# Two transformer blocks on 8 cores: GpSimd's ternary weight steps start no earlier than slot 3's first exponential, and every instruction order comes from other priorities

**Trace summary.** How to read it: one execution, slowest core, us unless ns; L and a number is a source line. 1 busy time by engine, 2 the same in 40 slices (tenths; PEclk the granted TensorE clock), 3 DMA queues, 4 the chain that set the end, 5 groups by cost and what they waited for, 6 DMA issues and landing times.

```text
span 215.9 us, 6765 instructions; the slowest of 8 cores (213.8 to 215.9 us)
## 1 busy us (share of the span) xinstructions
PE 195.9 (91%) x2525; PEld 122.4 (57%) x2525; DVE 169.1 (78%) x574; ACT 127.5 (59%) x262; POOL 81.9 (38%) x136
## 2 busy tenths in 40 slices
PE   7987999999999997999998999989876999999782
PEld 2564557665655764676574446556544656766371
DVE  0489998999979999988977899999730999941572
ACT  2233374647673576557466468565577668799720
POOL 8810031532798945534643044314331110022061
PEclk9999999999999999999999999999999999999998
DMA  5980003334910000241251330000044000000001
GB/s 147 256 122 12 6 17 95 86 77 132 197 11 2 0 5 2 58 118 28 77 123 49 92 77 5 1 5 3 2 112 93 6 1 5 7 1 3 3 12 36
DMA packets 17519, 11.24 MB, mean 52 GB/s; under 512 B 7109, under 2 KB 16069, under 8 KB 17477
## 3 DMA queue, kind: packets, MB, share of 16 engines
q1 hardware_dynamic: 17424, 10.64, 20.6%
q0 software_dynamic: 64, 0.18, 0.6%
HBM read 6.90 MB, written 2.23 MB: 42 GB/s over the span
## 4 chain that ended last, share of the span: by engine, by line
PE 55%; DVE 18%; issue 10%; ACT 7%; SPq 5%; DMA 3%; POOL 0%; DVEq 0%; POOLq 0%; ACTq 0%
PE ps_acc L1037 11%; PE ps_s L1045 8%; PE ps_st L1122 5%; DVE scratch L1598 5%; PE ps_acc L1030 5%; ACT probs L1161 4%; PE ps_st L1048 4%; PE ps_s L1048 3%; PE ps_st L1054 2%; SPq L853 2%; DMA QZ<-mrow_b 2%; PE ps_st L1045 2%; DVE mx L1601 1%; PE ps_s L1080 1%; PE ps_pt L913 1%
## 5 line engine op out<-in xcount | busy, mean ns | idle before, releaser
L1161 ACT ACTIVATE probs<-ps_st 128x512 f32<-128x512 f32 x152 | 84.7, 595 | 35.1 <-PE ps_st L1122 19.1
L1598 DVE CUSTOM_DVE_ANT_0 scratch<-ps_s,causal 128x256 bf16<-128x256 f32 (+3 forms) x128 | 63.3, 516 | 6.5 <-PE ps_s L1045 4.6
L1305 POOL TENSOR_SCALAR_AFFINE_SELECT probs<-probs 128x512 f32<-128x512 f32 (+1 forms) x40 | 21.7, 548 | 74.1 <-ACT probs L1161 73.7
L1601 DVE TENSOR_REDUCE mx<-ps_s 128x1 f32<-128x512 f32 x64 | 43.7, 682 | 7.3 <-PE ps_s L1048 7.2
L1045 PE MATMUL ps_s<-KT,queries 96*128 96x512 f32 (+2 forms) x96 | 32.9, 406 | 1.5 <-DVE mx L1601 1.1
L1122 PE MATMUL ps_st<-queries,KT 98*128 98x512 f32 x72 | 27.6, 435 | 0.0
L1030 PE MATMUL ps_acc<-probs,V 128*9 128x128 f32 x576 | 22.2, 273 | 2.5 <-ACT probs L1161 2.3
L1045 PEld LDWEIGHTS ps_s<-KT,queries 96*128 96x128 f32 x96 | 16.7, 189 | 10.5 <-DVE mx L1598 3.9
L1037 PE MATMUL ps_acc<-probs,V 128*32 128x256 f32 (+1 forms) x320 | 22.1, 366 | 0.2 <-issue 0.2
L1048 PE MATMUL ps_st<-QZ,KF 103*32 103x256 bf16 x448 | 20.5, 273 | 1.3 <-ACT probs L1161 0.5
L1037 PE MATMUL ps_acc<-probs,ones 128*32 128x256 f32 (+1 forms) x320 | 21.4, 358 | 0.0
(11 more groups left out here) (168 smaller groups left out, 301.6 us busy)
## 6 DMA issues: line engine op xcount, KB each, us to landing
queries<-QHL SPq DMA_DIRECT2D x24, 64.0 KB, 2.1
rope<-rope_in SPq DMA_DIRECT2D x4, 256.0 KB, 6.6
keys<-kq SPq DMA_DIRECT2D x8, 128.0 KB, 2.0
KF<-keys SPq DMA_DIRECT2D x4, 256.0 KB
packB<-packB_in SPq DMA_DIRECT2D x1, 963.0 KB, 7.7
xT<-xT_in SPq DMA_DIRECT2D x2, 256.0 KB, 5.4
xr<-xr_in SPq DMA_DIRECT2D x1, 512.0 KB, 13.8
packB<-packB_in SPq DMA_DIRECT2D x2, 256.0 KB, 3.1
```

Of the source, the lines that this page charges most:

```text
L1161: act.activation(probs[:, e % PROBS_RING, :], ps_st[e % ST_RING][:, :], ACT.Exp, scale=SCALE[GROUPS[E_STEPS[e][0]][0]]).then_inc(st_free, 1)
L1305: return pool.affine_select(out=view, in_=view, compare_op=ALU.is_ge, fill=0.0, base=0, pattern=[[0, heads], [1, P]], channel_multiplier=-1)
L1598: dve.tensor_tensor_reduce(out=scratch[:, m % 2, 0:w], in0=src, in1=(causal0, causal1)[l][:, 512 - w:512], scale=1.0, scalar=LOWEST, op0=A ...
L1601: dve.reduce_max(dst, src, axis=AX.X).then_inc(s_free, 1)
```

**Timings so far.**

| | us |
|---|---|
| median of 3 runs | 218.94 |
| the three runs | 217.32, 218.94, 219.88 |
| the profiled execution | 217.77 |
| its span on the slowest core | 215.9 |
| spans of the 8 cores | 213.8 to 215.9 |
| granted TensorE clock, each core | 0.996 to 0.998 |

**Task.**

```python
x = L0_attn_x
x = _layernorm(x + _L0_attn_ref(x, ...))   # 8 heads of 128, 2 KV heads with latent 32, causal softmax
x = _layernorm(x + _L0_ffn_ref(x, rhs))    # rows and rhs quantised to int8, 128 x 128 product
x = _layernorm(x + _L1_attn_ref(x, ...))   # 16 heads of 8, rope, causal softmax
x = _layernorm(x + _L1_ffn_ref(x, ...))    # 128 -> 512 -> 128

def _ternary(w):                           # in the last sublayer, for W1 and W2
    scale = jnp.maximum(jnp.mean(jnp.abs(w)), 1e-08)
    w_t = jnp.clip(jnp.round(w / scale), -1.0, 1.0)
    return w + jax.lax.stop_gradient(w_t - w)
h = jnp.einsum('bsd,fd->bsf', x, _ternary(W1)) + b1
h = jax.nn.gelu(h, approximate=False)
out = jnp.einsum('bsf,df->bsd', h, _ternary(W2)) + b2
```

**Change tried.** A need is added to each ternary step: besides the round that makes the scale ("SUM"), exponential 120, the first of group 11 (slot 3 of the second block), has to be done when the step is placed. It is a need of the order-making function only; no wait on a semaphore is added. Both tables of priorities are replaced throughout; the instructions themselves, their tiles and their number stay the same.

```diff
-        "Q": lambda: [r("WQ", arg)], ..., "SUM": lambda: [p("abs")], "ternary": lambda: [r("SUM")],
+        "Q": lambda: [r("WQ", arg)], ..., "SUM": lambda: [p("abs")], "ternary": lambda: [r("SUM"), (("exp", FIRST_E[-1]), 0)],
...
 BONUS = {
-    "WQ": 12000, "K": -4300, "QD": 290000, "Q": -203200, "V": -732000, "WVO": -1528400, "KA": -4700, "KB": -48300, "QS": -434100, "QC": -18800,
...
-    "RHS": -442800, "RSB": 130700, "abs": -144300, "SUM": 119100, "ternary": -2900,
+    "WQ": -87000, "K": 408400, "QD": 654800, "Q": -842600, "V": -869800, "WVO": -1935700, "KA": 243400, "KB": 34900, "KW": -110900, "QS": -710100,
...
+    "RHS": -1422900, "RSB": 67800, "abs": -14000, "SUM": -67700,
 }

 EARLY = {
-    "WQ 0": 68300, "K (0, 0)": -16500, "QD (0, 0, 0)": -92700, ...
...
+    "WQ 0": 13100, "K (0, 0)": 291200, "QD (0, 0, 0)": -58200, ...
...
```

More of the change, by code:

```diff
@@ L307, in needs_of @@
     return {
-        "Q": lambda: [r("WQ", arg)], "QD": lambda: [r("WQ", arg[0])], "RHS": lambda: [p("rhs")], "SUM": lambda: [p("abs")], "ternary": lambda: [r("SUM")],
+        "Q": lambda: [r("WQ", arg)], "QD": lambda: [r("WQ", arg[0])], "RHS": lambda: [p("rhs")], "SUM": lambda: [p("abs")], "ternary": lambda: [r("SUM"), (("exp", FIRST_E[-1]), 0)],
         "abs": lambda: [moved("W", 1)] + [moved("Q", (g, j)) for g in range(KV0) for j in range(REP)],
@@ L505 @@
 BONUS = {
[4 rows of a table removed]
-    "take_end": 64300, "H": 7800, "O": -135300, "exp": 88600, "values": -114500, "max": -5300, "split": 1936000, "X": 352200, "rhs": -46900,
-    "RHS": -442800, "RSB": 130700, "abs": -144300, "SUM": 119100, "ternary": -2900,
[4 rows of a table added]
+    "norm4": 136700, "take_end": 1400, "O": -103200, "exp": -54600, "values": -348900, "max": 16600, "split": 1197300, "X": 441400, "rhs": 306500,
+    "RHS": -1422900, "RSB": 67800, "abs": -14000, "SUM": -67700,
 }
 EARLY = {
[88 rows of a table removed]
[87 rows of a table added]
 }
```

**Effect.** The kernel now needs 1.6% more time.

The kernel after takes 223.01 us (median; 220.18 to 224.22) against 217.89 us before (217.09 to 219.88). The ratio is 1.016, with a 95% interval of 1.011 to 1.022: slower by 1.6%, and outside the range that was given. The profiled execution took 222.51 us.

The account below looks back on a forecast made before the run. TensorE was taken to bound the kernel where the ternary steps ran (60 to 80 us). The terms -0.3 + 0.2 - 1.0 made about -1.1 us, to 217.8 us, between 214.8 and 221.0.

Parts of the forecast that it names:

- The gain from the stretch 60 to 80 us: Taking the ternary steps out of 60 to 80 us returns at most TensorE's 0.32 us idle, plus a little; -0.3 us.
- The room for the steps in slot 3: Behind slot 3's first exponential, 177.5 to 200.94 us: 23.5 us of room, 11 to 16 us fit, 4 to 8 left.
- its price: In slot 3, a mask queues behind one ternary instruction, at most 1.58 us; expected cost 0.2 us.
- The new order as a gain of 1.0 us: New order of all engines acts on TensorE's idle time, 3.0 us in 160 to 180 us; minus 1.0 us expected.
- The other side: TensorE starved 3 us more in the second block's attention, or last ternary step ending after 201 us: 221.5 us.

**Why the prediction was wrong.**

**The main cause.** The change made the kernel 1.6% slower because TensorE now waits twice in the second block's attention, 1.07 us for a mask and up to 1.8 us for a transfer of row maxima, and on part of the cores its clock falls there from 2.4 to 1.2 GHz. With 13 matmuls on zeros put into those waits and two shorter ones beside them, nothing else changed, every core kept its full clock and the kernel took 1.010 times the kernel before (1.006 to 1.013) in place of 1.016 (1.011 to 1.022), although it had some 2.8 us more to do (an estimate: 13 at 0.22 us). It takes both waits: with the mask alone put ahead, no core fell at the first, but all 8 fell at the second and the ratio was 1.019. Cores of the changed kernel that kept the clock took 215.5 us in the median, 0.6 us more than the 214.9 us of the kernel before; the slowest core of an execution took 219.9 us in the median against 215.8 us. Of these 4.1 us some 3 to 3.5 us are the clock, by estimate: with the 13 matmuls the slowest core took 218.3 us and the cores at full clock 1.4 us more than without, which makes 3.0 us, and 4.1 less the 0.6 us makes 3.5 us.

**The gain from the stretch 60 to 80 us: right.** It was said that taking the ternary steps out of it returns next to nothing, as TensorE is busy for 19.68 of 20 us there. It was busy for 19.9 us afterwards, and GpSimd was busy for 9.3 us less.

**The room for the steps in slot 3: right, but not its price.** They ended in time, at 195.7 us on core 5, and no mask on the end's path was held up. (The room that was left by the prediction's own numbers is 4 to 9 us, not 4 to 8.) The price was put at 0.2 us, for a mask behind a ternary instruction, and it was 1.5 to 2 us. With the ternary steps alone moved late in the kernel before, it took 2.0 us more (219.69 against 217.67 us; the cores at full clock 1.5 us more), and with them left out of a variant of the kernel after (the mask put ahead, three steps of TensorE reordered), 2.0 us less. What was overlooked are VectorE's writes of the split maxima: two short instructions with two inputs in SBUF, 0.16 us each, took 0.71 and 1.06 us while a ternary instruction ran on GpSimd, and they stand ahead of the transfer that slot 3's exponentials wait for. In the kernel after they took 0.60 and 0.96 us. The reductions beside them, with one input, kept their 0.15 us. The Trainium skill, "SBUF — State Buffer", section "Who interferes with whom", says that the port pair shared by the two engines is an exclusive lock, and that a VectorE instruction with two SBUF inputs contends with a GpSimd instruction that reads SBUF: the trace agrees, as both writes ended within 0.02 us of the ternary instruction's end.

**The new order as a gain of 1.0 us: wrong, and the step that failed.** The prediction summed up TensorE's idle time (3.0 us in 160 to 180 us) as something that an order can win or lose one for one. At full clock that was not far off: late ternary steps cost 1.5 to 2 us and the cores at full clock took only 0.6 us more than before, so by difference the rest of the order wins about 1 us. That gain was not measured by itself. But a wait of 1.07 us for a mask and one of 1.33 us for a transfer left core 3 at 220.7 us, 5 us above the cores at full clock, because some 14 us of work behind them ran at half clock: the same sixteen matmuls took 1.04 in place of 0.62 us. The prediction took the clock of 0.996 to 0.998 for given. The Trainium skill, "TensorE: Matmul & The Clock Gate", section "A second HAM failure mode: psum-queue depth-cycling", tells of a kernel whose TensorE idles briefly and often between groups of matmuls, so that its clock goes back and forth between the two levels; the trace agrees, with no single wait longer than 1.8 us ahead of a fall in this kernel.

**Why the second wait differs from core to core.** It was the other half of what was overlooked. TensorE's code comes in packets of 16 KB. The new order makes 48 matmuls more of the same work, which moves the code against the packets, and in the changed kernel one of them fell into the transfer of the maxima on four cores: 4.4 to 5.0 us in place of 3.7 us from the transpose to the first exponential. With 149 waits on a semaphore already set put into TensorE's stream, which moved the packet, all 8 cores took 3.7 us. That alone did not make the kernel faster (1.015 times the kernel before): the wait for the mask stayed, and the cores at full clock took 1.5 us more. With 122 such waits put into the kernel before, five of its cores took 4.0 to 5.2 us, all five lost clock there, and it became 1.4% slower; part of that is the added waits, as the cores at full clock took 1.8 us more, and two falls at 131 us and one at 169 us are not at this transfer. The Trainium skill, "Runtime: NRT & Kernel Launch", section "Instruction fetch mechanics", states that code is refilled in blocks of 16 KiB, 256 instructions, over a DMA queue of the engine's own; the traces agree, with packets of 16 KB that come 255 to 258 TensorE records apart in the mean.

**The other side** was named: TensorE starved by 3 us in the second block's attention, 221.5 us. The place is right and the time is close, but that is in part luck: core 3's TensorE stood idle for 21.1 us of its span against 20.0 us before, 1 us more and not 3, and the rest was lost at half clock. Nothing in it said that waits of a microsecond would be multiplied.

**The base.** The forecast of 217.8 us was 0.5% below a base of 218.94 us, the median of three executions. Six, these three among them, gave 217.89 us, so a time of 217.8 us would have been no gain.

**What stays open.** Why cores with the same waits keep or lose the clock isn't settled: core 7 after had a wait of 1.25 us and kept it, and in the variant without ternary instructions a core fell behind one of 0.33 us. Why the packet of code falls into the transfer on four cores and comes 6 us behind the transpose on the other four, in the same program, isn't known. With the mask put ahead and the packet moved, the kernel took 1.0085 times the kernel before, 218.3 to 218.9 us where every core kept its clock; the added waits cost some of that, and how much was not measured by itself. A load of 16 KB made the way from transpose to use 0.3 to 1.8 us longer; one of the three issues on SyncE then took 1.3 to 1.8 us in place of 0.6 us on the four cores of the kernel after, but why is not shown.

**What to carry to other kernels.**

Where TensorE is near 90% busy, an order that leaves it several short waits close together can cost more than their sum, and one slow core of eight sets the time: look at each core's clock before reading the lines, and consider matmuls on zeros in a wait that can't be closed. GpSimd's long instructions are not free in a stretch because GpSimd is idle there: look for VectorE's two-input instructions on the path beside them. And a change of the number of instructions of TensorE moves its code loads, so a comparison of two orders also compares where these fall.

**What the runs showed of the hardware that was not expected.**

- Half clock for 14 us after waits of 0.76 and 1.33 us; the mean clock of the cores of one execution ranged from 0.964 to 0.998 in the same program.
- A code load of 16 KB (a packet of 0.9 to 1.5 us) that falls into a transfer of three times 4 KB makes its way from transpose to use 0.3 to 1.8 us longer (3.7 us without it).
- A VectorE instruction on 4 elements a partition can take 1.06 us instead of 0.16 us beside a GpSimd instruction of 1.09 us.
- 149 further waits of TensorE on a semaphore already set, spread over some 60 us, came with 1.5 us more on the full-clock cores of the changed kernel (217.0 against 215.5 us), and with 0.7 us more where the mask stood ahead as well (216.2 us).
